# Strassen products for both projections, in two phases, with float32 scores

### What is the reference?

```python
def reference(x, adj, weight, wq, wk):
    output = einsum('bni,io->bno', x, weight)
    q = einsum('bni,io->bno', x, wq)
    k = einsum('bni,io->bno', x, wk)
    alpha = einsum('bno,bmo->bnm', q, k)
    alpha = maximum(alpha, 0.0) * (adj != 0)
    alpha = softmax(alpha, axis=1)
    return layernorm(x + einsum('bnm,bmo->bno', alpha, output), axis=-1)
```

### Which lines change?

The whole of x is gone through twice. Phase one has 8 supergroups of 8 tiles (two of the old groups) and makes y and the scores; phase two has 32 pairs of tiles and makes v, the attend step and the output. In both phases the 2 x 2 blocks of the matrices are multiplied by seven products (Strassen, in Winograd's form) and not by eight: the seven sums of the blocks of M, and later of W, are held split in SBUF (`mc`), the sums of the blocks of x are made by GpSimd and VectorE, and the partial sums of the results by accumulation in PSUM, ScalarE copies and VectorE additions. Each product still takes three float32r passes. The scores are plain float32 matmuls of 64 stationary columns (one graph) by 64 moving columns, the two graphs of a tile writing the two halves of the partitions. The attention weights, hi and lo, are stored to DRAM and read back into the two diagonal blocks of a zeroed 128 x 128 tile (`bd`), so that the attend step gives both graphs at once in three passes and VectorE adds x straight from PSUM. The group loops are unrolled. The normalisation moves from VectorE to ScalarE.

The core of the diff:

```diff
+        def slot(s, k):
+            return (7 * s + k) % 2
+        def pieces(s, k):
+            return 4 * (7 * s + k)
+        def products(s, k, o):
+            return 4 * (7 * s + k) + o + 1
+        def slot_free(eng, s, k):
+            n = 7 * s + k
+            if n >= 2:
+                eng.wait_ge(prod_done, 4 * (n - 1))
+        MC_AT = {P1: 1, P7: 2, P2: 3, P6: 4, P4: 5, P5: 6, P3: 7}
+        WV_AT = {P6: 1, P7: 2, P4: 3, P1: 4, P5: 5, P2: 6, P3: 7}
...
         for d in range(C):
-            W_PARTS.append((raw_wq[:, 0, d, :], wq_hi[:, 0, d, :], wq_lo[:, 0, d, :], wq_t[0, d]))
...
+            def load_bd(j):
+                s, t = j // TILES, j % TILES
+                for a in range(2):
+                    for g in GRAPHS:
+                        sp.dma_start(bd[g, j % 2, a, :, g].bitcast(f32),
+                                     attn_d[s, :, g, t + 4 * a, :].rearrange("s p n -> p s n"))\
+                          .then_inc(bd_loaded[j % 2], 16)
...
+                    q = slice(k % 4 * P, k % 4 * P + P)
+                    last = m_passes(k, d, (wq0[:, 0, d, q], wq0[:, 1, d, q]))
...
-            for k in range(8, 16):
-                pe.wait_ge(m_lo_ready, k - 7)
-                if k == 8:
-                    pe.wait_ge(w_lo_split, 4 * C)
-                for d in range(C):
-                    last = m_passes(k, d)
-                last.then_inc(m_done, 1)
...
+            for d in range(C):
+                pe.wait_ge(w_lo_split, 3 * C + d + 1)
+                for k in range(8):
+                    if d == 0:
+                        pe.wait_ge(m_copied, k + 1)
+                    q = slice(k % 4 * P, k % 4 * P + P)
+                    last = m_passes(k, d, (wq1[:, d, 0, q], wq1[:, d, 1, q]))
+                    if d == C - 1:
+                        last.then_inc(m_done, 1)
+                if d == 3:
+                    last.then_inc(wq1_front_read, 1)
+            def product(s, k, o, dst, first):
+                sl = slot(s, k)
+                q = slice(o * P, o * P + P)
+                for c in range(HALF):
+                    r = slice(c * P, c * P + P)
+                    last = passes(dst, (mc[k][:, 0, c, q], mc[k][:, 1, c, q]),
+                                  (op[:, sl, 0, :, r], op[:, sl, 1, :, r]), first and c == 0, c == HALF - 1, chain=k != P2)
+                last.then_inc(prod_done, 1)
...
+            def score_block(b, y, first, last):
+                t0 = 4 if b in (B12, B22) else 0
+                for o in range(HALF):
+                    for t in range(TILES):
+                        for g in GRAPHS:
+                            r = slice(t * P + g.start, t * P + g.stop)
+                            done = nc.tensor.matmul(score_sum[g, t0 + t, :], xr[:, b, t, o * P + g.start:o * P + g.stop],
+                                                    y[:, o, r], start=(first and o == 0 and t == 0),
+                                                    stop=(last and o == HALF - 1 and t == TILES - 1),
+                                                    skip_group_check=True)
+                return done
+            def attend(j, b):
+                a, h = b // 2, j % 2
+                left_hi, left_lo = bd[:, h, a, 0, :], bd[:, h, a, 1, :]
+                pe.wait_ge(bd_loaded[h], 64 * (j // 2 + 1))
+                pe.wait_ge(vs_ready[b], j + 1)
+                wait(pe, added[b], j)
+                dst = psum[:, 4 + b, :]
+                passes(dst, (left_hi, left_lo), (vs[:, b, 0, :], vs[:, b, 1, :]), True, True).then_inc(attended[b], 1)
...
+            for s in range(SGS):
+                def ready(k):
+                    pe.wait_ge(op_ready, pieces(s, k) + 4)
+                    if s == 0:
+                        pe.wait_ge(mc_lo, MC_AT[k])
+                ready(P1)
+                for o in range(4):
+                    if s == 0:
+                        pe.wait_ge(m_copied, 9 + o)
+                    else:
+                        pe.wait_ge(c12_ready, 4 * s - 3 + o)
+                    product(s, P1, o, psum[:, o, :], True)
+                    if o == 0 and s > 0:
+                        pe.wait_ge(c12_ready, 4 * s)
+                        score_block(B12, y2, False, True).then_inc(scored, 1)
+                ready(P2)
+                for o in range(4):
+                    if o == 0:
+                        if s == 0:
+                            pe.wait_ge(m_copied, 16)
+                        else:
+                            pe.wait_ge(c11_ready, 4 * s)
+                    if o == 3:
+                        pe.wait_ge(c11_ready, 4 * s + 1)
+                    product(s, P2, o, psum[:, 4 + o % 3, :], True)
+                ready(P6)
+                for o in range(4):
+                    pe.wait_ge(p1_copied, 4 * s + o + 1)
+                    product(s, P6, o, psum[:, o, :], False)
+                    if o == 0:
+                        pe.wait_ge(c11_ready, 4 * s + 4)
+                        wait(pe, scores_read, s)
+                        score_block(B11, y1, True, False).then_inc(scored, 1)
+                ready(P7)
+                for o in range(4):
+                    pe.wait_ge(u2_copied, 4 * s + o + 1)
+                    product(s, P7, o, psum[:, o, :], False)
+                ready(P4)
+                for o in range(4):
+                    pe.wait_ge(u3_copied, 4 * s + o + 1)
+                    product(s, P4, o, psum[:, o, :], False)
+                ready(P5)
+                for o in range(4):
+                    pe.wait_ge(c21_ready, 4 * s + o + 1)
+                    product(s, P5, o, psum[:, o, :], True)
+                ready(P3)
+                for o in range(4):
+                    pe.wait_ge(c22_ready, 4 * s + o + 1)
+                    product(s, P3, o, psum[:, o, :], False)
+                    if o == 0:
+                        pe.wait_ge(c21_ready, 4 * s + 4)
+                        pe.wait_ge(c22_ready, 4 * s + 4)
+                        score_block(B21, y1, False, False)
+                        score_block(B22, y3, False, False).then_inc(scored, 1)
...
+            def pair_product(j, i, dst, first):
+                k = ORDER[i]
+                pe.wait_ge(vop_ready, 7 * j + i + 1)
+                if j == 0:
+                    pe.wait_ge(wv_lo, WV_AT[k])
+                for c in range(HALF):
+                    r = slice(c * P, c * P + P)
+                    last = passes(dst, (vop[:, i, 0, r], vop[:, i, 1, r]), (mc[k][:, 0, c, :], mc[k][:, 1, c, :]),
+                                  first and c == 0, c == HALF - 1, chain=k != P2)
+                last.then_inc(pair_done, 1)
+            for j in range(PAIRS):
+                chain = psum[:, j % 2, :]
+                if j < 2:
+                    pe.wait_ge(c12_ready, 4 * SGS - 3 + j)
...
-                    if oc == 0 and c % 4 == 0:
-                        pe.wait_ge(land_lo_split, x_part(g, TILES - 1, c // 4) + 1)
-                    o = slice(oc * P, oc * P + P)
-                    last = passes(proj[oc % 2], (m_hi[:, c, o], m_lo[:, c, o]), (xt_hi[:, c, :], xt_lo[:, c, :]),
-                                  c == 0, c == C - 1)
-                last.then_inc(y_done, 1)
-            def scores(g, oc):
-                if oc == 0:
-                    wait(pe, scores_read, g * 1)
-                pe.wait_ge(y_lo_ready, g * 8 + (oc + 1))
-                for t in range(TILES):
-                    r = slice(t * P, t * P + P)
-                    y_both = yt[:, oc % 2, t, :, :].rearrange("p s n -> p (s n)")
-                    nc.tensor.matmul(score_sum[:, t, :], xt_hi[:, oc, r], y_both,
-                                     start=(oc == 0 and t % 2 == 0), stop=False, skip_group_check=True)
-                    last = nc.tensor.matmul(score_sum[:, t, :], xt_lo[:, oc, r], y_both,
-                                            start=False, stop=(oc == C - 1 and t % 2 == 1), skip_group_check=True)
-                last.then_inc(scores_done, 1)
-            def v(g, t, h):
-                if t == 0:
-                    pe.wait_ge(y_lo_ready, g * 8 + (7 + h))
+                    pe.wait_ge(vs_ready[C21], j - 1)
+                pair_product(j, 0, chain, True)
+                if j == 0:
+                    pe.wait_ge(c12_ready, 4 * SGS)
+                    score_block(B12, y2, False, True).then_inc(scored, 1)
                 else:
-                    pe.wait_ge(v_lo_ready, g * 8 + (2 * t + h - 1))
-                if isinstance(g, int) and g == 0 and t == 0:
-                    pe.wait_ge(land_lo_split, W0 + C * (h + 1))
-                r, o = slice(t * P, t * P + P), slice(h * H, h * H + H)
-                for c in range(C):
-                    last = passes(proj[h], (xt_hi[:, c, r], xt_lo[:, c, r]), (wv_hi[:, c, o], wv_lo[:, c, o]),
-                                  c == 0, c == C - 1)
-                    if h == 1 and c == 3:
-                        last.then_inc(xt_front_free, 1)
```

(315 more changed lines are left out.)

721 lines of the change are left out of this document (412 added, 309 removed).

### Where does the old version spend its time?

The page is one execution under the profiler, slowest core; times in us unless marked ns, Lnnn a source line. Parts: engine busy times, 40 slices in busy tenths (PEclk is TensorE's granted clock), DMA queues, the critical chain, the costliest instruction groups (busy, mean ns, idle before and its releaser), DMA issues.

```text
span 1685.7 us, 21596 instructions
## 1 busy us (share of the span) xinstructions
PE 1667.2 (99%) x7808; PEld 1397.8 (83%) x7808; DVE 836.6 (50%) x1456; ACT 656.7 (39%) x1105; POOL 35.4 (2%) x69
## 2 busy tenths in 40 slices
PE   8999999999999999999999999999999999999997
PEld 7888888888888888888888888888888888888885
DVE  5224717355371735537173553717355371735536
ACT  5222615234161523516152351615335161533515
POOL 0000000000000000000000000000000000000000
PEclk9999999999999999999999999999999999999998
DMA  5112212113021210302121030212103021220301
GB/s 215 38 63 100 91 51 88 65 35 118 12 90 50 85 68 30 123 12 90 50 84 68 25 128 12 90 50 81 72 25 128 12 90 50 78 75 25 115 1 63
DMA packets 46102, 115.66 MB, mean 69 GB/s; under 512 B 5120, under 2 KB 7168, under 8 KB 46080
## 3 DMA queue, kind: packets, MB, share of 16 engines
q1 hardware_dynamic: 46080, 115.36, 19.5%
HBM read 81.79 MB, written 33.55 MB: 68 GB/s over the span
## 4 chain that ended last, share of the span: by engine, by line
PE 98%; DVE 1%; issue 1%; ACT 0%; DMA 0%; POOLq 0%; POOL 0%; SPq 0%; DVEq 0%
PE psum L255 29%; PE psum L256 29%; PE psum L257 29%; PE psum L311 4%; PE psum L309 4%; PE psum L341 3%; ACT gathered L416 0%; DMA raw_wk<-wk_t 0%; DVE rows_a L555 0%; DVE stats L558 0%; DVE v_split L454 0%; DVE rows_b L572 0%; DVE rows_c L572 0%; DVE wk_lo L454 0%; DVE rows_b L555 0%
## 5 line engine op out<-in xcount | busy, mean ns | idle before, releaser
L255 PE MATMUL psum<-xt_hi,m_hi 128*128 128x512 f32 x1024 | 399.6, 390 | 0.0
L256 PE MATMUL psum<-xt_lo,m_hi 128*128 128x512 f32 x1024 | 399.5, 390 | 0.0
L255 PE MATMUL psum<-wv_hi,xt_hi 128*128 128x512 f32 x1024 | 398.8, 389 | 0.0
L256 PE MATMUL psum<-wv_lo,xt_hi 128*128 128x512 f32 x1024 | 398.7, 389 | 0.0
L257 PE MATMUL psum<-xt_hi,m_lo 128*128 128x512 f32 x1024 | 398.3, 389 | 0.0
L257 PE MATMUL psum<-wv_hi,xt_lo 128*128 128x512 f32 x1024 | 398.3, 389 | 0.0
L454 DVE TENSOR_TENSOR yt<-psum,yt 128x512 fp32r<-128x512 f32 x128 | 88.5, 691 | 495.8 <-ACT yt L373 491.3
L416 ACT ACTIVATE gathered<-psum 64x512 f32<-64x512 f32 x512 | 303.4, 593 | 10.4 <-PE psum L341 1.5
L373 ACT ACTIVATE yt<-psum 128x512 fp32r<-128x512 f32 x128 | 76.5, 597 | 569.6 <-PE psum L257 569.2
L454 DVE TENSOR_TENSOR v_split<-psum,v_split 64x512 fp32r<-64x512 f32 x256 | 176.3, 689 | 104.1 <-ACT v_split L373 99.0
L257 PEld LDWEIGHTS psum<-xt_hi,m_lo 128*128 128x128 f32 x1024 | 192.3, 188 | 40.7
(11 more groups left out here) (47 smaller groups left out, 1030.6 us busy)
## 6 DMA issues: line engine op xcount, KB each, us to landing
landing<-x_t SPq DMA_DIRECT2D x128, 256.0 KB, 2.7
rows_a<-x SPq DMA_DIRECT2D x32, 512.0 KB, 3.6
out<-rows_a SPq DMA_DIRECT2D x32, 512.0 KB, 2.7
rows_b<-x SPq DMA_DIRECT2D x16, 512.0 KB, 4.7
rows_c<-x SPq DMA_DIRECT2D x16, 512.0 KB, 4.0
out<-rows_b SPq DMA_DIRECT2D x16, 512.0 KB, 2.8
out<-rows_c SPq DMA_DIRECT2D x16, 512.0 KB, 3.0
raw_wq<-wq_t SPq DMA_DIRECT2D x16, 256.0 KB, 8.2
```

Source lines behind the costliest of these rows:

```text
L255: nc.tensor.matmul(dst, left[0], right[0], start=first, stop=False)
L256: nc.tensor.matmul(dst, left[0], right[1], start=False, stop=False)
```

### What were the times without the change?

| what | value |
|---|---|
| time, median of 3 runs | 1686.28 us (1685.64 to 1687.2) |
| span of the profiled execution | 1685.7 us |
| PE busy, matmuls | 1667.2 us (99%), 7808 |
| DVE busy | 836.6 us (50%) |
| ACT busy | 656.7 us (39%) |
| POOL busy | 35.4 us (2%) |
| chain that ended last, by engine | PE 98%, DVE 1%, issue 1% |
| DMA | 115.66 MB, mean 69 GB/s |

### What was predicted before the run?

The prediction took TensorE's instruction stream to bound the kernel: 1686 us, less 113 for its changed matmuls, plus 35 for waits and weight sums, gives 1608 us, range 1550 to 1695 (faster 0.87, same 0.02, slower 0.11).

### Faster or slower?

New time over old: 1.0436, so slower.

The kernel after takes 1760.35 us (median of 4 runs, 1758.47 to 1760.87), against 1686.05 us before (1685.64 to 1687.2) on the same chip: a ratio of 1.0436 with a 95% interval of 1.0422 to 1.0451. It is 74 us slower, where 78 us faster was forecast.

The account below looks back on a forecast made before the run.

Parts of the forecast that it names:

- That TensorE's instruction stream would set the time, as long as the sums stay hidden: Whole kernel: TensorE, busy for all of 98.50 us in a steady group, bounds it while the new sums stay hidden.
- Waits of 0.3 us a pair, 10 us in all: Pairs of tiles: in-order waits that come back, perhaps 0.3 us a pair, 10 us in all.
- VectorE 16 us and ScalarE 11 us in a step of 21.8: Each pair of tiles: VectorE about 16 us and ScalarE about 11 us fit within TensorE's 96 passes, 21.8 us.
- New scores at 150 ns a matmul, 154 us: New score step: 1024 float32 matmuls of 64 by 64, estimated at 150 ns each, add 154 us.
- the terms for TensorE: TensorE's stream: -267 us from products, old scores and attend step, then +154 for new scores, leaving -113 us.
- The way to end slower that was named, score matmuls of 300 ns: New scores: weight reloads every pass make matmuls some 300 ns, adding 307 us, about 1761 us with waits; slower overall 0.11.
- -174 us for the seventh products: Projections: seven products for eight remove 768 of the 6144 passes, -174 us.
- -122 for the old scores: Old score step: its 1024 passes go, -122 us.
- +29 for the attend step: Attend step: grows from 256 to 384 passes, +29 us.
- 25 us for the sums of the weights: Before the first products and between phases: summing and splitting blocks of M and W costs about 25 us.
- VectorE's splits at 0.69 us each: VectorE, each pair of tiles: 14 splits and sums at 0.69 us each.

### Why was the prediction wrong?

The forecast was 1608 us (1550 to 1695); measured were 1760.35 us against 1686.05.

**That TensorE's instruction stream would set the time, as long as the sums stay hidden: wrong in phase two, and this is the main cause.** The forecast added up busy times and took everything else to be hidden behind 21.8 us of matmuls a step. Each step was closed instead by a ring through the one SyncE queue, which issued its transfers in the order of its instructions. The load of the next pair's x was put behind the stores of the last pair's rows, the wait for them to land, the loads of rows and four loads of attention weights; and those rows in turn were finished only behind the splits of the x loaded before, because VectorE's stream has them in that order. A step took 29.96 us in the trace, and 29.4 on average, for 21.76 us of matmuls. With that load alone moved one step earlier, the step took 22.5 us and the kernel 1555.44 us for 1760.35: 205 us, which turn a loss of 74 us into a gain of 131 (ratio to before 0.9222).

**Waits of 0.3 us a pair, 10 us in all: the term of the forecast that failed.** It was put down without a reason beside busy times, VectorE 16 us and ScalarE 11 us in a step of 21.8. The sums were right (16.9 and 10.1 us in the trace), but a busy sum says nothing of a ring. TensorE waited 150.5 us for ScalarE's copies. The code had the cause before any run: two buffers for x, and a load that is put in the queue only after the pair in the *other* buffer has been split, behind the waits for two stores to land. To relax the count of splits that the load waits for, at its old place in the queue, gave 1754.86 us, 5 us less: its place held it, not that wait. With the load early TensorE's waits for ScalarE are 15.1 us, near the 10 forecast.

**The clock was not in the forecast.** Of the 205 us, 134 are idle time of TensorE and 71 are matmuls that ran longer. In the kernel after, TensorE's timeline over the start of a step shows it:

```profile
1175.42 0.39 PE L324 MATMUL psum<-mc,vop 128*128 128x512 f32 x1
1180.12 0.50 PE L322 MATMUL psum<-mc,vop 128*128 128x512 f32 x1 [4.31 <-ACT u L487]
1180.45 0.39 PE L323 MATMUL psum<-mc,vop 128*128 128x512 f32 x1
1180.68 0.45 PE L324 MATMUL psum<-mc,vop 128*128 128x512 f32 x1
1180.93 0.63 PE L322 MATMUL psum<-mc,vop 128*128 128x512 f32 x1
1181.36 0.63 PE L323 MATMUL psum<-mc,vop 128*128 128x512 f32 x1
```

and the windows of one us there:

```profile
1175.00:1176.00 1.00, 0.81 (x4) 0.34 (x2) 0.00 (x0) 0.00 (x0) 0.00 (x0) 1.00 0.22 82
...
1182.00:1183.00 1.00, 1.00 (x3) 0.79 (x3) 0.96 (x2) 0.00 (x0) 0.82 (x1) 0.50 0.00 0
...
1185.00:1186.00 1.00, 1.00 (x5) 0.56 (x3) 0.45 (x1) 1.00 (x1) 0.00 (x0) 1.00 0.00 0
```

After an idle stretch of 4.31 us, and 0.8 us after the first pass behind it, the granted clock goes to 0.50, which is 1.2 GHz, and passes start 427 ns apart, not 227, for about 3 us. From 1180.12 to 1184.33 there are eleven distances between starts, 4.21 us, where 227 ns each would be 2.50: the idle stretch cost 1.7 us more once it was over. Over the kernel, 134 us more of idle time went with 71 us more of busy time. The Trainium skill ("TensorE: Matmul & The Clock Gate", What's actually happening) says that the clock has a half and a full rate, set by how busy the array has been; the trace agrees (0.50 behind the idle stretch, 1.00 again later in the step).

**New scores at 150 ns a matmul, 154 us: mis-sized.** They cost 62 ns each (3.95 us for 64), 63 us in all. This term was 90 us too dear, on the side that helps, so the range failed in spite of it. With the measured price the terms for TensorE come to 1686 - 267 + 63 = 1482 us; with the load early the kernel took 1555. Of the 73 us between, 55 are idle time (73.4 us for 18.5 before); the other 18 were not taken apart. The way to end slower that was named, score matmuls of 300 ns, did not happen; its 1761 us agree with the measured time by chance.

**-174 us for the seventh products, -122 for the old scores, +29 for the attend step: right.** In phase one a supergroup takes 84.0 us; 336 passes of 227 ns and 128 score matmuls of 62 ns are 84.2. In phase two the step comes to its 96 passes exactly (21.76 us) once the load is early and GpSimd's sums are cut to 32 of 512 columns.

**25 us for the sums of the weights: too small.** TensorE waited 7.77 us and 5.6 us at the start of phase one and 25.7 us at its end, 39 us, and the granted clock was 0.50 behind each, for 5 us behind the last. The last wait is another order of instructions: GpSimd idles 21.05 us for the value weights to land, makes two sums of them, and only then the sums of x for TensorE's next product:

```profile
769.62 4.49 POOL L926 TENSOR_TENSOR mc_raw<-mc_raw,mc_raw 128x2048 f32<-128x2048 f32 x1 [21.05 <-DMA mc_raw<-w_v]
774.19 4.49 POOL L929 TENSOR_TENSOR wv_s<-mc_raw,mc_raw 128x2048 f32<-128x2048 f32 x1
778.64 5.83 POOL L929 TENSOR_TENSOR op_raw<-xr 128x512 f32<-128x512 f32 x4
```

It is read from the trace; moving it was not tried.

**VectorE's splits at 0.69 us each: too low for some.** Beside GpSimd's sums a split of two SBUF operands takes longer: in the step of 29.96 us it took 1.15 to 1.77 us, where an addition from PSUM between them took 0.68. The Trainium skill ("GPSIMD Engine Reference", 1. Specifications) says that GpSimd shares its SBUF interfaces with VectorE, to the cost of instructions with two SBUF inputs; the trace agrees. ScalarE hardly waited for the sums themselves, 3.3 us in the whole kernel. With GpSimd's sums cut to 32 of 512 columns the kernel took 1703.21 us for 1760.35, and 1533.3 for 1555.44 with the early load: 57 us while the splits lay in the ring, 22 us once they did not.

### What carries over to other kernels?

Before adding up busy times, walk each in-order queue once around the loop, the DMA-issuing one above all: a load that stands behind a store's completion closes a ring when that store, by data or only by the order of an engine's instructions, waits for the load before. Here no engine but TensorE was busy for more than 17 of the 30 us. Two buffers gave their step of lead only once the load was issued when its own buffer was free, and not one step later behind other waits. An idle stretch of 4.31 us on TensorE cost 1.7 us on top of its length, since the passes behind it ran at half the clock for about 3 us.

### What was not expected of the hardware?

- A float32 matmul of 64 stationary columns by 64 moving ones, the two graphs of a tile in alternate halves of the partitions, costs 62 ns from start to start, 3.95 us for 64 of them. Each leaves two records in the trace.
- The same VectorE split of 512 columns from SBUF takes 0.68 us with GpSimd idle and up to 1.77 us beside its sums. At the start of phase one, four such splits took 11.19 us, one of them 5.08, beside two GpSimd sums of 2048 columns.
- Taking 5 us of GpSimd work a step away gave 57 us in one order of the loads and 22 us in the other: in these runs GpSimd's sums cost 1.8 us a step while the splits that they slow lay on the ring, and 0.7 once they did not.
